# Attention scores as three 64-row blocks on two row halves of the array, in pairs of steps

**Profile.** One profiled execution on the slowest core, in us unless ns is written; L12 is line 12 of the kernel. 1 busy time (PEld: TensorE's weight loads), 2 busy tenths in 40 slices (PEclk: granted clock), 3 DMA queues, 4 the chain that ended last, 5 costly groups with the idle time before them and its releaser, 6 DMA issues. The chain is left out here.

```text
span 7839.1 us, 66268 instructions
## 1 busy us (share of the span) xinstructions
PE 5760.8 (73%) x20508; PEld 1817.3 (23%) x20508; DVE 5275.5 (67%) x6448; ACT 4167.2 (53%) x4660; POOL 2468.8 (31%) x1952
## 2 busy tenths in 40 slices
PE   7000005477999779579999779669999778899998
PEld 3000002331222124222222124222222224222222
DVE  6788878966788778668878777668888788200001
ACT  4333311146888625248888524258888434366663
POOL 0677720005677400006667300017666200000000
PEclk8555557678999888779999888779999888899999
DMA  2899961228999921438999812449999613300002
GB/s 101 213 226 225 214 179 27 65 105 215 225 224 217 213 76 42 126 130 207 227 225 219 210 32 62 117 154 215 227 231 220 164 38 77 76 18 18 10 18 71
DMA packets 343057, 1108.77 MB, mean 141 GB/s; under 512 B 120108, under 2 KB 122616, under 8 KB 324312
## 3 DMA queue, kind: packets, MB, share of 16 engines
q1 hardware_dynamic: 248176, 650.03, 27.7%
q0 software_dynamic: 69632, 402.67, 26.6%
q10 hardware_dynamic: 24872, 51.61, 2.0%
HBM read 522.23 MB, written 179.31 MB: 89 GB/s over the span
## 5 line engine op out<-in xcount | busy, mean ns | idle before, releaser
L647 ACT ACTIVATE mix_p<-mix_ps_s,keep_temp 128x1024 f32<-128x1024 f32 x1760 | 2107.7, 1199 | 589.6 <-PE mix_ps_s L614 587.8
L869 DVE TENSOR_TENSOR_SCAN mix_ps_h<-mix_ps_h,mix_carry,mix_dbu 128x512 f32<-128x512 f32 x1536 | 1973.7, 1285 | 395.5 <-ACT mix_ps_h L786 191.2
L614 PE MATMUL mix_ps_s<-mix_q,mix_k 96*128 96x512 f16 x7040 | 1848.2, 386 | 252.2 <-DMA mix_v<-scratch_v 164.3
L825 POOL TENSOR_TENSOR mix_dbu<-mix_du,mix_bc 128x512 f32<-128x512 f32 x1536 | 2006.2, 1658 | 46.1 <-DMA mix_bc<-scratch_bc 33.2
L628 PE MATMUL mix_ps_o<-mix_p,mix_v 128*64 128x512 f32 x7040 | 1913.3, 622 | 11.1 <-ACT mix_o L671 10.9
L786 ACT ACTIVATE mix_ps_h<-mix_delta,keep_a 128x512 f32<-128x512 f32 x1536 | 1055.5, 687 | 797.4 <-DVE mix_hc L883 712.4
L883 DVE TENSOR_TENSOR mix_hc<-mix_ps_h,mix_bc 128x512 f32<-128x512 f32 x1536 | 1035.8, 674 | 255.4 <-DMA mix_y<-mix_hc 254.7
L614 PEld LDWEIGHTS mix_ps_s<-mix_q,mix_k 96*128 96x128 f16 x7040 | 549.2, 98 | 2124.0 <-issue 1252.3
L983 PE MATMUL l0post_ps_ps<-l0post_acc,keep_w_out 128*96 128x512 f32 x384 | 194.3, 645 | 1099.7 <-DVE l0post_acc L1032 1099.7
L1381 DVE SCALAR_TENSOR_TENSOR l1pre_qkv<-l1pre_pad,keep_dw,l1pre_qkv 96x2048 f32<-96x2048 f32 x384 | 880.6, 2339 | 3.7
L667 DVE COPY mix_o<-mix_ps_o 113x512 f32<-113x512 f32 x16 | 11.1, 691 | 1037.4 <-PE mix_ps_o L628 1037.4
(11 more groups left out here) (161 smaller groups left out, 4276.3 us busy)
## 6 DMA issues: line engine op xcount, KB each, us to landing
mix_y<-mix_hc POOLq DMA_DIRECT2D x256, 1536.0 KB, 11.9
mix_bc<-scratch_bc SPq DMA_DIRECT2D x512, 512.0 KB, 5.3
scratch_u<-l0pre_u_conv SPq DMA_DIRECT2D x12, 2048.0 KB, 6.3
scratch_z<-l0pre_z_silu ACTq DMA_DIRECT2D x12, 2048.0 KB, 6.7
mix_delta<-scratch_delta SPq DMA_DIRECT2D x48, 512.0 KB, 13.6
mix_du<-scratch_u SPq DMA_DIRECT2D x48, 512.0 KB, 15.9
scratch_y<-mix_y SPq DMA_DIRECT2D x16, 1536.0 KB, 18.1
l0post_y_in<-scratch_y SPq DMA_DIRECT2D x24, 1024.0 KB, 7.4
```

Source lines behind the costliest of these rows:

```text
L614: mm = pe.matmul(self.s_ps[:, g % self.s_bufs, cols], self.k[:, kv, t * 128:(t + 1) * 128], self.q[:, qb, part, cols], start=(part == 0), ...
L647: act.activation(self.p[:, g % 3, :], self.s_ps[:, g % self.s_bufs, :], ACT.Exp, bias=self.keep["temp"][:, 1, h:h + 1], scale=self.keep["t ...
L825: pool.tensor_tensor(dbu[:, q % DBUS, :], du[:, j % 2, m, cols], bc[:, a % BCS, 0, cols], ALU.mult).then_inc(dbu_ready, 1)
L869: dve.tensor_tensor_scan(h[:, q % HBANKS, :], h[:, q % HBANKS, :], dbu[:, q % DBUS, :], carry[:, col:col + 1], ALU.mult, ALU.add).then_inc ...
```

**Old kernel.**

| what | before |
|---|---|
| median of three runs | 7839.63 us (7825.22 to 7841.16) |
| the profiled execution, its own time | 7840.84 us |
| span of its profile | 7839.1 us |
| TensorE matmul busy | 5760.8 us, 73% |
| VectorE busy | 5275.5 us, 67% |
| ScalarE busy | 4167.2 us, 53% |
| GpSimd busy | 2468.8 us, 31% |
| mean granted TensorE clock | 0.837 |
| 6720 to 7770 us: TensorE busy, ScalarE busy, clock | 1026.71 us, 621.77 us, 0.98 |
| 1820 to 2640 us: TensorE, VectorE, ScalarE busy, DMA share | 784.40, 678.60, 684.55 us, 0.92 |
| 2900 to 3380 us: TensorE, VectorE, ScalarE busy | 382.70, 355.32, 185.56 us |

**Reference program.**

```python
b, c, h, w = (2, DIM, 64, 64)            # the batch is 4 here; DIM = 192, HEADS = 4, h * w = 4096
...
q = _l2norm(q, axis=2)                   # q, k, v: [b, heads, 48, 4096]
k = _l2norm(k, axis=2)
attn = jnp.einsum('bhdn,bhdm->bhnm', q, k) * temperature[None]
attn = jax.nn.softmax(attn, axis=-1)
out = jnp.einsum('bhnm,bhdm->bhdn', attn, v)
```

**Modification.** The four products of high and low parts (`PARTS`) are laid out as 192 rows per head in DRAM, 48 channels times four, cut into three blocks (`NSB`) of 64 rows. A step of `scores` becomes six matmuls of 64 rows by 512 columns: three blocks for the first 512 queries on array rows 0 to 63, three for the other 512 on rows 64 to 127, taken in turn. In `mix` the steps go in pairs: scores of two steps, then the weighing of two. The keys have one buffer with three blocks in place of two; the next head's keys come in quarters, as the quarters of the head before are used up. q and k are written to DRAM four rows blocks at a time in that order, so twice the bytes are stored; the keys' load doubles, from 96 to 192 rows of 4,096, and the queries' load keeps its bytes, in rows of 512 in place of 1,024. In `l1pre` two tiles are views of the key buffer.

```diff
+SB = 16
+NSB = HD // SB
+PARTS = ((0, 0), (1, 0), (0, 1), (1, 1))
+QTR = KT // 4
...
-        self.k = ph.sb("k", [2 * HD, self.kv_bufs, L], F16)
+        self.k = ph.sb("k", [128, NSB, L], F16)
-        self.q = ph.sb("q", [2 * HD, self.q_bufs, 2, TC], F16)
+        self.q = ph.sb("q", [128, self.q_bufs, NSB, BANK], F16)
...
+    def load_keys(self, sp, i, part):
+        if i >= 1:
+            sp.wait_ge(self.s_ready, KT * (i - 1) + QTR * (part + 1))
+        cols = slice(part * QTR * 128, (part + 1) * QTR * 128)
+        for half in range(2):
+            sp.dma_start(self.k[half * 64:(half + 1) * 64, :, cols], self.dk[self.units[i][0], :, :, cols]
+                         ).then_inc(self.k_in[part], 16)
...
         for half in range(2):
-            dst = slice(half * HD, (half + 1) * HD)
-            if self.new_head(i):
-                sp.dma_start(self.k[dst, kv, :], self.dk[half, rows, :]).then_inc(sem, 16)
-            for part in range(2):
-                sp.dma_start(self.q[dst, qb, part, :], self.dq[part, rows, ds(col, TC)]).then_inc(sem, 16)
+            sp.dma_start(self.q[half * 64:(half + 1) * 64, qb, :, :], self.dq[h, :, :, ds(col + half * BANK, BANK)]
+                         ).then_inc(sem, 16)
+        if i == 0:
+            for part in range(KT // QTR):
+                self.load_keys(sp, i, part)
         if self.new_head(i):
...
-        for half in range(2):
-            cols = slice(half * BANK, (half + 1) * BANK)
-            for part in range(2):
-                mm = pe.matmul(self.s_ps[:, g % self.s_bufs, cols], self.k[:, kv, t * 128:(t + 1) * 128],
-                               self.q[:, qb, part, cols], start=(part == 0), stop=(part == 1))
+        if t % QTR == 0 and self.new_head(i):
+            pe.wait_ge(self.k_in[t // QTR], 32 * (self.order.index(self.units[i][0]) + 1))
+        for n in range(NSB):
+            for half in range(2):
+                rows, cols = slice(half * 64, (half + 1) * 64), slice(half * BANK, (half + 1) * BANK)
+                mm = pe.matmul(self.s_ps[:, g % self.s_bufs, cols], self.k[rows, n, t * 128:(t + 1) * 128],
+                               self.q[rows, qb, n, :], start=(n == 0), stop=(n == NSB - 1))
         mm.then_inc(self.s_ready, 1)
...
     def tensor(self, pe, g):
+        behind = 2
+        if self.pairs:
+            if g % 2 == 0:
+                return
+            self.scores(pe, g - 1)
+            if g >= 3:
+                behind = 3
         self.scores(pe, g)
         if g >= 2:
+            self.weigh(pe, g - behind)
+        if behind == 3:
             self.weigh(pe, g - 2)
...
-        att = Attention(ph, keep, dram, b, units, *((2, 1) if scan else (3, 2)))
+        att = Attention(ph, keep, dram, b, units, *((2, 1) if scan else (3, 2)), pairs=True)
...
                     for part, (src, ready) in enumerate(((hi, hi_ready), (lo, lo_ready))):
                         sp.wait_ge(ready, 2 * (j + 1))
-                        sp.dma_start(dst[part, (j % NCB) * CB:(j % NCB + 1) * CB, :], src[:, :]).then_inc(parts_stored, 16)
+                        for i in range(4):
+                            if PARTS[i][1 if j < NCB else 0] == part:
+                                sp.dma_start(dst[:, i * SB:(i + 1) * SB, :], src[:, :]).then_inc(parts_stored, 16)
```

More of the change, by code:

```diff
@@ L527, with __init__ @@
 class Attention:
-    def __init__(self, ph, keep, dram, b, units, s_bufs, o_bufs):
+    def __init__(self, ph, keep, dram, b, units, s_bufs, o_bufs, pairs=False):
+        self.pairs = pairs
         self.keep, self.units, self.steps = keep, units, len(units) * KT
@@ L540, in __init__ @@
         pick = lambda name: dram[name][ds(b, 1)]
-        self.dq = pick("q").rearrange("a s c l -> (a s) c l")
-        self.dk = pick("k").rearrange("a s c l -> (a s) c l")
+        self.dq = pick("q").rearrange("a h n r l -> (a h) r n l")
+        self.dk = pick("k").rearrange("a h n r l -> (a h) r n l")
         self.dv = pick("v").rearrange("a h p t c -> (a h) p t c")
@@ L553, in __init__ @@
         self.loaded = [ph.sem(f"attn_in{i}") for i in range(2)]
+        self.k_in = [ph.sem(f"k_in{i}") for i in range(KT // QTR)]
         self.ones, self.s_ready, self.p_ready = ph.sem("v_ones"), ph.sem("s_ready"), ph.sem("p_ready")
@@ L565, in need @@
     def need(self, i):
-        return sum(16 * (7 if self.new_head(j) else 4) for j in range(i % 2, i + 1, 2))
+        return sum(16 * (3 if self.new_head(j) else 2) for j in range(i % 2, i + 1, 2))
+    def load_keys(self, sp, i, part):
[5 more added lines that the diff above has]
+                         ).then_inc(self.k_in[part], 16)
     def load(self, sp, i):
         rows, col, kv, qb = self.unit(i)
-        sem = self.loaded[i % 2]
+        h, sem = self.units[i][0], self.loaded[i % 2]
         if i >= 2:
@@ L574, in load @@
         for half in range(2):
-            dst = slice(half * HD, (half + 1) * HD)
-            if self.new_head(i):
-                sp.dma_start(self.k[dst, kv, :], self.dk[half, rows, :]).then_inc(sem, 16)
-            for part in range(2):
-                sp.dma_start(self.q[dst, qb, part, :], self.dq[part, rows, ds(col, TC)]).then_inc(sem, 16)
+            sp.dma_start(self.q[half * 64:(half + 1) * 64, qb, :, :], self.dq[h, :, :, ds(col + half * BANK, BANK)]
[3 more added lines that the diff above has]
+                self.load_keys(sp, i, part)
         if self.new_head(i):
-            sp.dma_start(self.v[:, kv, :, 0:HD], self.dv[self.units[i][0]]).then_inc(sem, 16)
+            sp.dma_start(self.v[:, kv, :, 0:HD], self.dv[h]).then_inc(sem, 16)
     def store(self, sp, i):
@@ L705, in scan_and_attend @@
         swap_at = [min(STATES * (2 * i + 1) // (2 * NU) + BCS, STATES - 1) for i in range(NU)]
+        keys_at = {STATES * (4 * (i - 1) + part + 1) // (4 * NU) + 2: (i, part)
+                   for i in range(1, NU) if att.new_head(i) for part in range(KT // QTR)}
         def place(q):
@@ L752, in _ @@
                         load_bc(sp, a)
+                        if a in keys_at:
+                            att.load_keys(sp, *keys_at[a])
                         if a in swap_at:
@@ L763, in _ @@
                         swap_units(i)
+                        if i + 1 < NU and att.new_head(i + 1):
+                            for part in range(KT // QTR):
+                                att.load_keys(sp, i + 1, part)
                 if NU:
@@ L1073, in layer1_project @@
         sq = ph.sb("sq", [CB, 2, TC])
-        vt = ph.sb("vt", [128, 2, KT, HD])
         hi = ph.sb("hi", [CB, L], F16)
@@ L1084, in layer1_project @@
         att = Attention(ph, keep, dram, b - 1, units, 2, 1)
+        spare = att.k[:, :, :].rearrange("p n l -> p (n l)").bitcast(F32) if units else ph.sb("vt", [128, 2 * KT * HD])
+        vt = spare[:, 0:2 * KT * HD].rearrange("p (h t c) -> p h t c", h=2, t=KT)
         w_loaded, x_norm, border = ph.sem("w_loaded"), ph.sem("x_norm"), ph.sem("border")
@@ L1098, in layer1_project @@
         if units:
-            fin_x = ph.sb("fin_x", [CB, NCB * BANK])
+            fin_x = spare[0:CB, 2 * KT * HD:2 * KT * HD + NCB * BANK]
             fin_out = sq[:, :, :].rearrange("p i (k l) -> p i k l", k=NCB)
@@ L1104, in layer1_project @@
             views = [[att.p[0:CB, i, :] for i in range(3)],
-                     [v_flat[:, 0:NCB * BANK], v_flat[:, NCB * BANK:2 * NCB * BANK], fin_x[:, :]]]
+                     [v_flat[:, 0:NCB * BANK], v_flat[:, NCB * BANK:2 * NCB * BANK], fin_x]]
             fin_o, fin_r, fin_x1 = ([views[i][k].rearrange("p (k l) -> p k l", k=NCB) for i in range(2)] for k in range(3))
@@ L1167, in _ @@
                                      ).then_inc(inv_b_in, 16)
-                    dst = dram["q" if j < NCB else "k"][ds(b, 1)].rearrange("a s c l -> (a s) c l")
+                    heads = slice(j % NCB * CB // HD, (j % NCB + 1) * CB // HD)
+                    dst = dram["q" if j < NCB else "k"][ds(b, 1), heads].rearrange("a h n r l -> (a h n) r l")
                     for part, (src, ready) in enumerate(((hi, hi_ready), (lo, lo_ready))):
                         sp.wait_ge(ready, 2 * (j + 1))
-                        sp.dma_start(dst[part, (j % NCB) * CB:(j % NCB + 1) * CB, :], src[:, :]).then_inc(parts_stored, 16)
+                        for i in range(4):
+                            if PARTS[i][1 if j < NCB else 0] == part:
+                                sp.dma_start(dst[:, i * SB:(i + 1) * SB, :], src[:, :]).then_inc(parts_stored, 16)
                     if j == NQK - 2 and units:
@@ L1188, in _ @@
                         load_piece(sp, i + 2)
-                sp.wait_ge(parts_stored, 16 * 2 * NQK)
+                sp.wait_ge(parts_stored, 16 * 4 * NQK)
                 for i in range(2 if units else 0):
@@ L1339, in unload_v @@
                         dst = dram["v"][ds(b, 1)].rearrange("a h p t c -> p (a h) (t c)")
```

(6 more changed lines are left out.)

**After the run.** Faster: a run takes 0.92% less time than it did.

The kernel with the change took 7760.59 us, the median of four runs (7756.39 to 7771.28), beside 7835.12 us before, now of four runs too (7825.22 to 7841.16): a ratio of 0.9908, with a 95% interval of 0.9891 to 0.9925. That is faster by 75 us. The profiled execution took 7756.39 us; its span is 7754.5 us, 84.6 us less than before.

What follows compares the result with a forecast made beforehand. Only the last stage was taken as bound by TensorE: 165 us off there, 24 beside the scan, 10 in other stages, less 15 for loads and stores, sum 184, so 7655 us, between 7565 and 7770.

Steps and rivals of the forecast that it cites:

- Two row halves run at once, 0.24 us less a step: Last stage, score matmuls: six on half the rows, two at once, cost three slots, about 0.24 us less for each step.
- The inference from column halves: Weighing's four matmuls on two column halves took 1.01 us, not 1.88; row halves of the scores were assumed to do the same.
- Pairs give another 0.08 us, an estimate: Last stage: pairs halve the changes between the two kinds of matmul, an estimated 0.08 us less for each of 512 steps.
- Beside the scan 8 us a stage come back, 24 in all, from the time that VectorE waits for ScalarE's decay: Three scans beside attention: of a 48 us ceiling each, 8 us comes back; VectorE waits 59.6 us for decay there.
- The larger loads and stores cost 15 us, with "twice the key bytes": Loads and stores: 15 us lost to their larger size; key bytes taken as twice, DMA engines 0.92 busy beside the scan.
- The other stages give 10 us more: Stages other than the last and those beside the scan: VectorE leads there, and 10 us more comes off.
- The other side, six slots at 8500 us: Row halves take turns: scores cost 1.45 us a step, shared stages some 150 us more each, near 8500 us; slower 0.14.

**Why the prediction was right in direction and too large by 110 us.**

The forecast was a gain of 184 us, from 7840 to 7655 us, and the measured gain was 75 us, to 7761 us. The main cause of the measured outcome: two row halves at once and steps in pairs took 178 us off the scores of the last stage, but the layout moves four times the key bytes, and these loads cost 104 us in the three stages in which attention shares the DMA engines with the scan. With a head's key loads cut to the bytes of before, all else kept, these three stages took 2744 us and not 2848, and the kernel 7683 us, though filling the rest of the key tile held VectorE for 12.8 us in each of three other stages. An estimate without that hold is some 7645 us.

- *Two row halves run at once, 0.24 us less a step.* Right. With one row half for every score matmul, twelve matmuls took 2.69 us; on two halves they take 1.40. Without pairs a step of the last stage fell from 1.98 to 1.76 us, 0.22 us. The inference from column halves held: 59 float32 matmuls took 0.47 us each one by one (at a mean granted clock of 0.92, so a little less at full clock), and four on two column halves 1.01 us. The Trainium skill (TensorEngine Tiling (Array Packing), Theoretical Speedup) gives up to 2 times for a contraction of 64 rows or fewer; this trace agrees with 1.92.
- *Pairs give another 0.08 us, an estimate.* Right in kind, too small: a step fell from 1.76 to 1.63 us, 0.13 us, and both its parts are shorter, the scores (0.75 to 0.70 us) and the weighing (1.01 to 0.94 us). The estimate had looked for it in the scores alone. The Trainium skill (TensorEngine Tiling (Array Packing), Key Properties) says that a change of tiling mode drains TensorE; the run without pairs is in line with it. The two terms together were put at 165 us and measured 178.
- *Beside the scan 8 us a stage come back, 24 in all, from the time that VectorE waits for ScalarE's decay.* Right in kind, but it shows only once the key loads are cut: then the three shared stages were 37 us shorter than before the change, and within the first scan the wait for decay fell from 27.5 to 19.9 us. In the kernel as changed the same stages grew by 67 us.
- *The larger loads and stores cost 15 us, with "twice the key bytes".* This is the step that failed, in its reason and in its size. The layout stores 192 rows a head, twice the 96 of before, and the prediction took the load to be twice as large too. But each of the two row halves of the array needs all 192 in its own rows of the on-chip memory, SBUF: 384 rows, four times the bytes. In the stretch of one scan the keys' loads went from 6 to 24 of 384 KB, on DMA engines whose busy share of 0.92 the prediction named but did not price. The runs showed 104 us for the key loads in the three shared stages alone. They act in two places there. ScalarE issues its first loads for 39.1 us and not 30.0 before the scan can begin (28.0 us with the old key bytes), and within the first scan VectorE waits 82.3 us and not 70.2 for the DMA that adds up its results (69.9 us with the old key bytes). The last stage's first values came 12 us later as well, a wait of 34.60 us and not 22.46.
- *The other stages give 10 us more.* They do not: beside attention the three `l0post` stages (the end of the state-space layer) grew by 4 us and the three `l1pre` (q, k and v) by 14. In the tail of the last `l1pre` VectorE waits 17.45 us for the reciprocal sums where it waited 6.33. That wait is still there with the old key bytes (18.09 us), so it is not the keys'. The doubled stores of q and k, 25 MB more in all, are queued ahead of those loads and may be the cause; no run shows it.
- *The other side, six slots at 8500 us.* It did not come; forced onto one row half the kernel took 8825 us, slower yet than that.

The time lies inside the range of 7565 to 7770 us, but no term of the prediction reaches that far up, so this is no merit of its sum. Without its 15 us for loads and stores the forecast would be 7641 us, near the 7645 estimated for the old key bytes. That is luck in part: the last stage gave 13 us more than forecast, the shared stages 13 more, the other stages 28 less.

Two things stay open: what the 18 us of `l0post` and `l1pre` come from (the doubled stores, and the rows of 1,024 bytes in which queries now come, are candidates), and whether the key loads in the course of the scan cost by their bytes or by their number, since the run with the old bytes has 12 of them beside the first scan and not 24. For the first loads of a stage it is not the number: two DMAs in place of eight with the same bytes left the kernel at 7769 us.

**What to carry to other kernels.**

When operands are laid out so that two parts of the array can work at once, count the copies that the layout needs in SBUF, row by row of the destination, before costing the loads: to use both row halves, this layout needs the keys on each of them, and here the key loads cost 104 us in three stages against the 178 us gained in another. Price such a load in every stage that makes it, and above all where the DMA engines, not TensorE, are nearly full. Where two kinds of matmul with different tilings take turns, batching two of each kind is worth a separate look; here it gave 66 of 178 us, and without it the whole change was worth 0.15%. When a run fills a tile instead of loading it, check what the fill holds up before reading the total; here it hid 36 us.

**What the runs showed that was not expected.**

- Issuing can hold an engine for as long as a stage's start lasts. At the start of a shared stage ScalarE's last two loads took 21.79 us to issue, in a start that moves 4.7 MB on its queue, 35.66 us when the same bytes came in fewer DMAs, and 21.12 us with half the bytes. All of a start's loads together took 39.1, 40.6 and 28.0 us to issue, so the total goes with the bytes and the last row only shows where the hold falls. The Trainium skill (DMA: Bandwidth & Descriptors, Issuing engines are not separate DMA queues) calls the time of initiating a DMA usually small beside the DMA itself; with this much queued it was not: the four loads of queries at that start landed a median of 8.3 us after their issue. And it stood ahead of the scan.
- A constant fill on GpSimd slowed VectorE. Two VectorE instructions on 96x4096 took 17.57 us beside it and 4.73 us in the first image of the same run, where there is no fill.
- With all scores on one row half, TensorE in `l0post` was granted a clock of 0.50, its 1.2 GHz level, from 6843 to 6983 us, although it was busy for 139.75 of these 140 us; it had been idle for 53.91 us before. In the kernel as changed, `l0post` began its matmuls after 58.16 us of idle time and did them (2760 to 2820 us) at 0.95. The row of the first, busy times by stretch in the order TensorE, its weight loads, VectorE, ScalarE, GpSimd, then clock, DMA share and GB/s:

```profile
6843.00:6983.00 140.00, 139.75 (x307) 31.80 (x308) 61.13 (x53) 37.33 (x31) 0.00 (x0) 0.50 0.25 82
```

Scores on half of the array, in turn with the weighing, did not bring the clock up there; in the last stage of the same run, where the two alternate in pairs, they were done at 0.99. Why is not shown.
